# A mixture-of-experts layer: every token through all eight experts, against tokens sorted into expert tiles by indirect DMA

## The edit

Stage D now also works out a place for each token and each of its two experts: counts of the tokens before it by a matmul with a triangle of ones, and places rounded up so that each expert's tokens begin a new tile of 128. Eight indirect DMAs on GpSimd write the normed tokens to a table of 15 tiles in DRAM; four plain DMAs bring it back in chunks. Stage E turns the tiles, computes 512 hidden columns (h1 and h3 of 256) of one tile's tokens with the weights of its expert, whose number TensorE reads from SBUF into a register, turns the product, multiplies by W2, and stores the result in a second DRAM table. Eight indirect DMAs gather each token's two rows; VectorE weights and adds them. The biases come in as bf16 matmuls of three parts. The two multiplications of stage E on GpSimd are gone, and all tables of places are new.

```diff
-E = dict(pitch=10,
-         PE=dict(G=0, h3=2, h1=6, w2=19, turn=171),
-         ACT=dict(G=0, t=7, out=165),
-         DVE=dict(u=3, v=8, res=173, g=None),
-         POOL=dict(s=8),
-         bank=dict(h1=(0, 0), h3=(0, 0), G=0, y=2))
...
+E = dict(pitch=12, dma_pitch=0,
+         PE=dict(reg=-25, z=(-30, 18, 66, 112), h=-21, tv=-17, w2=-11, gb=163),
+         ACT=dict(aff=(-29, 25, 67, 116), t=-20, vt=-16, ye=-10),
+         DVE=dict(lo=(-27, 21, 68, 121), u=-19, v=-18, diag=158, gbc=165, res=178),
+         POOL=dict(gather=163),
+         SP=dict(zl=(-36, -28, 22, 63), ys=(27, 79, 127, 163)),
+         bank=dict(z=2, h=(0, 0), tv=(0, 0), y=(0, 0), gb=0))
+F = dict(PE=dict(turn=197, V=(203, 204, 206, 206, 208, 215, 216, 222)),
...
+            def load_slots(it, g):
+                b, (first, last) = batch(it, "E"), CHUNKS[g]
+                sp.wait_ge(scattered, 16 * 2 * NT * (b + 1))
+                full_tile(sp, it, "z", g - 1)
+                sp.dma_start(slot_in[:, 0:last - first, :],
+                             zslots[first * P:last * P, :].rearrange("(t p) d -> p t d", p=P)).then_inc(z_loaded, 16)
+            def store_slots(it, g):
+                b, (first, last) = batch(it, "E"), CHUNKS[g]
+                if b:
+                    sp.wait_ge(gathered, 16 * 2 * NT * b)
+                need(sp, it, "E", "ye", last - 1)
+                sp.dma_start(yslots[first * P:last * P, :].rearrange("(t p) d -> p t d", p=P),
+                             slot_out[:, 0:last - first, :]).then_inc(y_stored, 16)
...
-            def swiglu(it, m):
-                need(pool, it, "E", "vv", m)
-                if m:
-                    need(pool, it, "E", "gg", m - 1)
-                done("E", "gs", pool.tensor_tensor(tmp_s[:], act_t[:, m % 2, :], vg[:, m % 2, :], ALU.mult))
-                pool.wait_ge(EV["E"]["gs"].sem, NM * sum(on_pool(at) for at in range(-1, it)) + m + 1)
-                done("E", "gg", pool.tensor_tensor(vg[:, m % 2, :], tmp_s[:], vg[:, m % 2, :], ALU.add))
+            def scatter(it, n):
+                b = batch(it, "D")
+                if n == 0:
+                    if b:
+                        pool.wait_ge(z_loaded, 16 * len(CHUNKS) * b)
+                    else:
+                        pool.wait_ge(cleared, 16 * len(CHUNKS))
+                    need(pool, it, "D", "vz", 1)
+                    need(pool, it, "D", "vix")
+                pool.indirect_dma_start(
+                    zslots, bass.IndirectOffsetOnAxis(ap=route["idx"][b % 2][:, n:n + 1], axis=0),
+                    zD[:, n % NT, :], None).then_inc(scattered, 16)
+            def gather(it, n):
+                b = batch(it, "E")
+                if n == 0:
+                    pool.wait_ge(y_stored, 16 * len(CHUNKS) * (b + 1))
+                    need(pool, min(it, NB - 1 - OFF["D"]), "D", "vh")
+                    need(pool, it, "E", "vx", 0, 1)
+                pool.indirect_dma_start(
+                    y_back[:, n, :], None, yslots,
+                    bass.IndirectOffsetOnAxis(ap=route["idx"][b % 2][:, n:n + 1], axis=0)).then_inc(gathered, 16)
...
-            def e_gate(it, e):
-                if e >= 2:
-                    need(act, it, "E", "vu", 2 * e - 3)
-                else:
-                    need(act, it, "E", "vu", NM - 3 + 2 * e, 1)
-                done("E", "aG", act.activation(gate_b[:, e % 2, :], full(act, it, f"G{e}"), ACT.Copy))
-            def e_tanh(it, m):
-                src = full(act, it, f"h1_{m}")
-                if m >= 2:
-                    need(act, it, "E", "gg", m - 2)
-                done("E", "at", act.activation(act_t[:, m % 2, :], src, ACT.Tanh, scale=0.5,
-                                               bias=half_b1[:, m:m + 1]))
-            def e_out(it):
-                done("E", "ays", act.activation(act_t[:, 0, :], full(act, it, "y"), ACT.Copy,
-                                                scale=mod[0][:, it + OFF["E"], GB:GB + 1]))
+            def e_affine(it, g):
+                n = (CHUNKS[g][1] - CHUNKS[g][0]) * P
+                src = full(act, it, f"z{g}")[:, 0:n]
+                need_tile(act, it, "vl", g - 1)
+                done("E", "ah", affine(hA[:, 0:n], src, 0, batch(it, "E"), CB, SB))
+                full_tile(act, it, "h", CHUNKS[g][0] - 1)
+                done("E", "ah", affine(hAh[:, 0:n], src, 0, batch(it, "E"), CB, SB))
+            def e_tanh(it, k):
+                src = full(act, it, f"h{k}")[:, 0:HID]
+                need_tile(act, it, "vu", k - 2)
+                done("E", "at", act.activation(th[:, buffer_of(it, k), :], src, ACT.Tanh, scale=0.5))
+            def e_turned(it, k):
+                need_tile(act, it, "pw2", k - 2)
+                done("E", "vt", act.activation(vT[:, buffer_of(it, k), :], full(act, it, f"tv{k}")[:, 0:HID], ACT.Copy))
+            def e_out(it, k):
+                stored = len(CHUNKS) * batch(it, "E") + k // 4
+                if k % 4 == 0 and stored:
+                    act.wait_ge(y_stored, 16 * stored)
+                if k == NT - 1 and runs("E", it - 1):
+                    need(act, it - 1, "E", "vm")
+                done("E", "ye", act.activation(slot_out[:, k % 4, :], full(act, it, f"y{k}")[:, 0:P], ACT.Copy))
...
+            def d_route(it):
+                g, r, bank = small_of["D"], route, full(dve, it, "d_rank")
+                b = batch(it, "D")
+                rank = bank[:, 0:NT * NE].rearrange("p (t e) -> p t e", t=NT)
+                counts = bank[:, NT * NE:NT * NE + NE]
+                every = [P, NT, NE]
+                chained(it, "D", dve.tensor_tensor(
+                    r["over"], counts.unsqueeze(2).broadcast_to([P, NE, 4]),
+                    edges[:, 0:4].unsqueeze(1).broadcast_to([P, NE, 4]), ALU.is_gt))
+                chained(it, "D", dve.reduce_sum(r["cnt"][:], r["over"], AX_X))
+                chained(it, "D", dve.tensor_tensor(
+                    r["part"], r["cnt"][:].unsqueeze(1).broadcast_to([P, NE, NE]), upto[:], ALU.mult))
+                chained(it, "D", dve.reduce_sum(r["ends"][:], r["part"], AX_X))
+                chained(it, "D", dve.scalar_tensor_tensor(
+                    out=r["at"][:], in0=r["cnt"][:], scalar=-1.0 * P, in1=r["ends"][:], op0=ALU.mult, op1=ALU.add))
+                dve.tensor_tensor(r["below"][0:1], r["ends"][0:1].unsqueeze(1).broadcast_to([1, 16, NE]),
+                                  edges[0:1].unsqueeze(2).broadcast_to([1, 16, NE]), ALU.is_le)
+                done("D", "vpos", dve.scalar_tensor_tensor(
+                    out=r["pos"], in0=r["at"][:].unsqueeze(1).broadcast_to(every), scalar=1.0, in1=rank,
+                    op0=ALU.add, op1=ALU.add))
+                need(dve, it, "D", "vpos")
+                dve.reduce_sum(r["tile"][0:1], r["below"][0:1], AX_X)
+                chained(it, "D", dve.tensor_tensor(r["pos"], r["pos"], r["oh"][:], ALU.mult))
+                if b >= 2:
+                    full(dve, it - 1, "h0")
+                    dve.wait_ge(gathered, 16 * 2 * NT * (b - 1))
+                done("D", "vte", dve.tensor_scalar(r["te"][b % 2][0:1], r["tile"][0:1], NE - 1.0, None, ALU.min))
+                dve.reduce_max(r["most"][:], r["pos"], AX_X)
+                chained(it, "D", dve.reduce_sum(r["both"][:], r["pos"], AX_X))
+                dve.tensor_scalar(r["idx"][b % 2][:, 0:NT], r["most"][:], -1.0, None, ALU.add)
+                done("D", "vix", dve.scalar_tensor_tensor(
+                    out=r["idx"][b % 2][:, NT:2 * NT], in0=r["both"][:], scalar=-1.0, in1=r["most"][:],
+                    op0=ALU.add, op1=ALU.subtract))
+                chained(it, "D", dve.tensor_tensor(r["eq"], r["pos"],
+                                                   r["most"][:].unsqueeze(2).broadcast_to(every), ALU.is_equal))
+                need(dve, it, "D", "vgt")
+                chained(it, "D", dve.tensor_tensor(r["eq"], r["eq"], g["gt"][:], ALU.mult))
+                chained(it, "D", dve.reduce_sum(r["g2"][b % 2][:, 0, :], r["eq"], AX_X))
+                chained(it, "D", dve.tensor_tensor(r["eq"], g["gt"][:], r["eq"], ALU.subtract))
+                chained(it, "D", dve.reduce_sum(r["g2"][b % 2][:, 1, :], r["eq"], AX_X))
...
-            def d_lo(it):
-                need(dve, it, "D", "ah", 2)
-                done("D", "vhl", dve.tensor_tensor(hAl[:], flat(zD), hAh[:].bitcast(F32), ALU.subtract))
-            def e_gated(it, m):
-                need(dve, it, "E", "aG", m // 2)
-                if m:
-                    need(dve, it, "E", "vv", m - 1)
+            def e_lo(it, g):
+                n = (CHUNKS[g][1] - CHUNKS[g][0]) * P
+                need(dve, it, "E", "ah", 2 * g + 1)
+                done("E", "vl", dve.tensor_tensor(hAl[:, 0:n], hA[:, 0:n], hAh[:, 0:n].bitcast(F32), ALU.subtract))
+            def e_gated(it, k):
+                need(dve, it, "E", "at", k)
                 done("E", "vu", dve.scalar_tensor_tensor(
```

(174 more changed lines are left out.)

349 lines of the change are left out of this document (211 added, 138 removed).

## What the kernel has to compute

```python
scores = jax.nn.softmax(xf @ Wg.T, axis=-1)
expert_weights, expert_indices = jax.lax.top_k(scores, K)        # K = 2 of E = 8
expert_weights = expert_weights / expert_weights.sum(-1, keepdims=True)
gates = (jax.nn.one_hot(expert_indices, E) * expert_weights[..., None]).sum(axis=1)
h1 = _lora_in(xf, W1, b1, A1, B1)                                # hidden width 256
h3 = _lora_in(xf, W3, b3, A3, B3)
g = jax.nn.silu(h1) * h3
y_e = _lora_out(g, W2, b2, A2, B2)
y = jnp.einsum('te,ted->td', gates, y_e)
```

## Baseline

| | before |
|---|---|
| median of three | 1450.53 us |
| profiled execution | 1449.13 us, span 1447.4 us |
| PE / PEld busy | 1344.4 (93%) / 783.9 (54%) |
| DVE / ACT / POOL busy | 794.8 (55%) / 794.4 (55%) / 618.9 (43%) |
| chain that ended last | PE 72%, DVE 14%, ACT 7%, issue 6%, POOL 1% |
| granted TensorE clock, mean | 0.981 |

### One profiled run, no edit

The page is one execution under the profiler, slowest core; times in us unless marked ns, Lnnn a source line. Parts: engine busy times, 40 slices in busy tenths (PEclk is TensorE's granted clock), DMA queues, the critical chain, the costliest instruction groups (busy, mean ns, idle before and its releaser), DMA issues.

```text
span 1447.4 us, 21235 instructions
## 1 busy us (share of the span) xinstructions
PE 1344.4 (93%) x7250; PEld 783.9 (54%) x7250; DVE 794.8 (55%) x2111; ACT 794.4 (55%) x1862; POOL 618.9 (43%) x503
## 2 busy tenths in 40 slices
PE   7896999999999999999999999999999999988885
PEld 6663555555555555555555555555555555545442
DVE  5777645555655565555755565555845454434234
ACT  1323566655665566556665566555664666566640
POOL 3000456445562446435562455435463456423320
PEclk8999899999999999999999999999999999999996
DMA  7400000000000000000000000000000000000000
GB/s 214 131 1 0 1 1 1 1 1 0 1 1 15 1 1 1 1 16 1 1 2 0 16 0 1 1 15 1 1 1 0 9 1 1 1 8 1 1 8 7
DMA packets 20420, 16.94 MB, mean 12 GB/s; under 512 B 5893, under 2 KB 16602, under 8 KB 20186
## 3 DMA queue, kind: packets, MB, share of 16 engines
q1 hardware_dynamic: 19760, 14.75, 3.6%
q10 hardware_dynamic: 554, 0.84, 0.2%
HBM read 13.49 MB, written 2.10 MB: 11 GB/s over the span
## 4 chain that ended last, share of the span: by engine, by line
PE 72%; DVE 14%; ACT 7%; issue 6%; POOL 1%; ACTq 0%; DMA 0%; DVEq 0%; POOLq 0%
PE psum L1556 10%; PE psum L1585 9%; PE psum L1571 8%; PE psum L1366 7%; PE psum L1516 7%; PE psum L1367 5%; PE psum L1368 5%; DVE negmax L1136 4%; PE psum L1616 3%; PE psum L1599 3%; ACT arena L822 3%; PE psum L1485 2%; PE psum L1486 2%; PE psum L1362 2%; PE psum L1607 2%
## 5 line engine op out<-in xcount | busy, mean ns | idle before, releaser
L675 POOL TENSOR_TENSOR arena<-arena,rden 128x1024 f32<-128x1024 f32 (+3 forms) x256 | 323.0, 1272 | 549.5 <-DVE rden L1142 549.4
L822 ACT ACTIVATE arena<-psum,negmax 128x512 f32<-128x512 f32 (+3 forms) x512 | 263.6, 526 | 164.0 <-DVE negmax L1136 158.3
L1136 DVE TENSOR_REDUCE negmax<-psum 128x2 f32<-128x1024 f32 (+3 forms) x256 | 204.9, 822 | 126.9 <-PE psum L1560 125.0
L683 POOL TENSOR_TENSOR tmp_s<-act_t,vg 128x512 f32<-128x512 f32 x112 | 142.9, 1276 | 213.0 <-DVE vg L1102 213.0
L1556 PE MATMUL psum<-ks,qs 64*128 64x512 f32 (+3 forms) x1024 | 199.0, 478 | 14.2 <-ACT arena L822 12.3
L837 ACT ACTIVATE arena<-psum 128x1024 f32<-128x1024 f32 (+3 forms) x256 | 173.1, 706 | 65.5 <-PE psum L1571 65.5
L1585 PE MATMUL psum<-arena 128*64 128x128 f32 (+3 forms) x1024 | 192.6, 457 | 1.0 <-DVE x L1163 0.9
L1571 PE MATMUL psum<-ident,arena 128*128 128x128 f32 x1280 | 176.8, 277 | 5.7 <-ACT arena L802 3.4
L1571 PEld LDWEIGHTS psum<-ident,arena 128*128 128x128 f32 x1280 | 143.3, 140 | 65.2 <-issue 46.9
L1092 DVE SCALAR_TENSOR_TENSOR tmp_u<-psum,cols,gate_b 128x512 f32<-128x512 f32 x128 | 95.8, 748 | 110.5 <-PE psum L1368 105.4
L685 POOL TENSOR_TENSOR vg<-tmp_s,vg 128x512 f32<-128x512 f32 x112 | 143.4, 1280 | 8.8
(11 more groups left out here) (235 smaller groups left out, 2132.1 us busy)
## 6 DMA issues: line engine op xcount, KB each, us to landing
x<-in_L_attn_input_seq SPq DMA_DIRECT2D x8, 256.0 KB, 3.7
arena<-in_L_ffn_w_out SPq DMA_DIRECT2D x2, 1024.0 KB, 5.5
out_x<-x SPq DMA_DIRECT2D x8, 256.0 KB, 2.3
arena<-in_L_attn_qkv_w SPq DMA_DIRECT2D x1, 1536.0 KB, 8.2
arena<-in_L_ffn_W SPq DMA_DIRECT2D x1, 1024.0 KB, 5.8
wo<-in_L_attn_out_w SPq DMA_DIRECT2D x1, 512.0 KB, 8.9
act_t<-in_L_wmod ACTq DMA_DIRECT2D x1, 384.0 KB, 4.1
vg<-in_L_wmod ACTq DMA_DIRECT2D x1, 384.0 KB, 5.5
```

The source lines that it names most:

```text
L675: done("B", "gP", pool.tensor_tensor(p, p, rden[:, j % 2, i, :].unsqueeze(2).broadcast_to([P, 2, (TILES[i] + 1) * P]), ALU.mult))
L683: done("E", "gs", pool.tensor_tensor(tmp_s[:], act_t[:, m % 2, :], vg[:, m % 2, :], ALU.mult))
L822: done("B", "aex", act.activation(tile_prob(i)[:, a], tile_scores(it, i)[:, a], ACT.Exp, bias=negmax[at], accum_out=den[at]))
L1136: done("B", "vnm", dve.reduce_max(negmax[:, j % 2, i, :], tile_scores(it, i), AX_X, negate=True))
```

## Measured

New time over old: 1.030, so slower.

The kernel got slower: 1492.54 us median (1492.12 to 1494.93), beside 1450.9 us for the kernel before in the same runs; the ratio is 1.030, with a 95% interval of 1.0285 to 1.0315. The span grew by 43.1 us, from 1447.4 to 1490.5.

What follows compares the result with a forecast made beforehand. The prediction took TensorE to bound the kernel, busy 155.2 of 160 us mid-run. From 1450.5 us it took off 112 for seven iterations and added 5 for the first batch: 1344, given as 1345 us, range 1285 to 1440.

Steps and rivals of the forecast that it cites:

- Step 1: TensorE, per iteration: about 65 us of work removed and 46 us added, so it gives back about 19 us.
- the 32 triples of matmuls: Expert work removed from TensorE per iteration: 32 triples of f32r matmuls at 1.31 us, 42 us.
- the passes of W2: Expert work removed from TensorE per iteration: 32 passes of W2 at 0.535 us, 17 us.
- my allowance of 2 to 6 us for the addresses: Work added to TensorE per iteration: register loads and address arithmetic, priced by no profile row, 2 to 6 us.
- Step 2: Seven full iterations: of TensorE's 19 us, 16 us each become gain, 112 us together, since attention partly waits on itself.
- Step 3: VectorE swaps 24 us for about 20, GpSimd loses 41 us for 16 indirect DMAs; neither becomes the bound.
- the way to a slower kernel: Eight indirect DMAs over 2 us each before attention's norm: iterations gain 19, lose about 25 us; 1500 us. Slower: chance 0.19.
- Step 4: First batch: TensorE's saving and the unhidden latency of round trips through DRAM about cancel, perhaps +5 us.

## Review

### Why the prediction was wrong

**The main cause.** The forecast was 1345 us, and the kernel took 1492.5, 43 us of span more than before. The cause of the slowdown is the indirect form of the DMAs in the round trip through DRAM: sixteen calls per batch on GpSimd, 1.25 us each from start to start, in rows of eight. Before attention starts nothing hides them; mid-run the gathers hold attention up and the scatters do not. With each row of eight replaced by two plain DMAs of the same bytes the kernel took 1438.4 us, 54 us less and just under the kernel before. With only the gathers made plain it took 1461.7 us.

The forecast missed by nearly 150 us, and the slowdown is the smaller part of that. The seven iterations from the first to the last start of attention were to gain 112 us and gained 8; the start was to cost 5 us and cost 50.6.

**Step 1, TensorE's saving of 19 us per iteration: mis-sized, about twice too large.** I priced matmuls by busy time over count, 0.39 us for an f32r matmul of 512 columns. They overlap. The timeline of the kernel before shows it (start, length in us):

```profile
801.76 0.40 PE L1366 MATMUL psum<-hAh,w1h 128*128 128x512 f32 x1
801.99 0.39 PE L1367 MATMUL psum<-hAl,w1h 128*128 128x512 f32 x1
802.22 0.39 PE L1368 MATMUL psum<-hAh,w1l 128*128 128x512 f32 x1
802.45 0.39 PE L1531 MATMUL psum<-wvh,hBh 128*128 128x512 f32 x1
```

Each is 0.39 us long, but the next starts 0.23 us later. Summed from start to start over five iterations, stage E (layer 0's experts) and its gates took 45.6 us of TensorE per iteration, not 65: the 32 triples of matmuls 27, not 42, and the passes of W2 13, not 17. The same sum for the kernel after is 32.5 us without most of the wide bias matmuls, whose records are missing; with 15 of them at 0.23 us it is 36 us, an estimate. So the saving is about 10 us, and no more than 13. The new matmuls with weights by register address are no slower than the old (0.392 us long, median, with a register instruction of 46 ns ahead of each), so my allowance of 2 to 6 us for the addresses was not the trouble. The Trainium skill says in Perfetto Trace Analysis, section Identifying the Most-Contended Engine, that matmul busy time is not a good measure of how close a kernel is to its roofline, because pipelined matmuls look smaller in the trace. This trace agrees that busy time misleads, but here the matmuls look longer than what they cost: of each 0.39 us, 0.16 lie under the next matmul, and where that belongs to another line both groups count them.

**Step 2, 16 of 19 us become time: wrong.** I had seen that attention waits on itself, and took off only 3 us. (I also took a window of 160 us for an iteration; by the marks one takes 165.2 us.) In the kernel before, 7.4 us of matmuls removed from each iteration (the low parts of h3) shortened it by 3.0 us, 4 parts in 10. By that share a saving of 10 us is worth 4, and the kernel with plain DMAs fits it: its period, from one start of attention to the next, is 161.1 us against 165.2. TensorE's idle time per iteration rose instead, from 5.0 us to 12.4 in that kernel. Which wait of attention's chain takes the rest was not tested.

**Step 3, "neither becomes the bound" for VectorE and GpSimd: wrong in kind.** GpSimd did lose work (43% busy before, 31% after). But the new calls sit in a chain. Mid-run the eight gathers hold back attention's norm, and VectorE's add waits for the rows: 2.6 to 2.8 of the 4.1 us that an iteration had gained were given back, and plain gathers alone returned them. So an iteration gained 1.5 us where I had forecast 16. I had named this chain as the way to a slower kernel, at over 2 us a call, 25 us per iteration and 1500 us. That total came near the measured one by luck: a call holds GpSimd for about 0.97 us and the next starts 1.25 us after it, mid-run the loss was a tenth of 25 us, and the slowdown was at the start.

**Step 4, "+5 us" for the first batches: ten times too small, and the whole of the slowdown.** It was 50.6 us. Attention started at 203.5 us instead of 152.9. TensorE stood still for 18.5 and 22.8 us at the tiles of the first and second batch. The second stall I had not thought of: with the new places the second batch's tiles stand ahead of attention's first work in TensorE's queue, and their scatters stand behind the first batch's gathers in GpSimd's. Of the 50.6 us, plain DMAs gave back 20.1, and leaving out the first two batches' scatters as well 4.4 more (the kernel took 1434.2 us). The other 26 are no round trip: with the first batch's gather freed of its wait on top of that, the kernel took 1434.1 us, the same. In that run's trace about 11 us are longer setup (the first LSTM gate matmul is at 43.1 us and not at 32.0), 6 us are what routing and weighting add ahead of attention's norm, in order on VectorE, and 13 us are two tiles of the second batch that TensorE works through, one after the other at half clock, between the norm and attention; 4 us come back elsewhere. No run takes out one of these by itself, nor the half clock.

**What held.** The saving on VectorE and GpSimd is there (busy time 795 to 741 us and 619 to 461 us), but no run shows that it bought time. With rows moved at the cost of plain DMAs the kernel was faster than before, by 0.6%; that is a stand-in, as its rows do not go where the routing wants them.

### What to carry to other kernels

Price a pipelined matmul by the distance from one start to the next, not by its length, and take off a few matmuls to see what TensorE's time is worth before counting on it: in the kernel before 0.4 us of time for each us. A reordering by indirect DMA costs its calls in series (1.25 us for 128 rows) plus landing and load; count that chain in full for the first batches, where nothing runs beside it, and for each engine's queue ask what stands behind the wait. In a software pipeline what is placed ahead of the first steady iteration is paid in full (here 50.6 us), while the steady gain is cut by what else bounds the iteration (here to 1.5 us each).

### What the runs showed of the hardware

- A GpSimd indirect DMA of 128 rows of 512 bytes holds the engine for 0.94 to 1.0 us in most calls (the longest for 1.86), and the next starts 0.30 us later, so eight take 10 us; a plain one of 512 such rows holds it for 0.77 us. The Trainium skill says in DMA: Bandwidth & Descriptors, section SWDGE vs HWDGE vs iDMA, that a core of GpSimd computes the descriptors of such DMAs in software. No run here separates that work from the rest of a call; the trace shows only that the calls don't overlap one another.
- Reading 15 expert numbers from SBUF into TensorE's registers took 1.58 us (median), once for each of the eight batches; a matmul addressed by one of them is as long as any other (0.392 us).
- After a stall of 22.8 us TensorE's granted clock was 0.50 through the next 20 us, in which TensorE was busy for 12.3 us (180 to 200 us), and a matmul of 512 columns took 0.63 us.
